# Graph layers on destination rows kept in SBUF, with one fused node stage

## What was changed

Block 2's last stage and all five `attend`/`update_nodes` pairs are replaced by a fused node stage, a fill, and five smaller stages that touch only destination rows.

- `mark_tiles` writes, once, for each tile of 128 edges a 128 x 128 matrix that says which edges share a destination (`seg`), and flags of where segments begin, go on and cross tiles.
- Block 2's sum carries a tag in a column behind each row it scatters: the place of the edge that wrote it. It is zero where no edge points.
- `dense_chain` takes all nodes through block 2's norm and all five layers as if no edge pointed to any, 500 nodes at a time and channel by channel, and writes one table for each layer (6 in all). 100 chunks in six rounds are 600 items.
- `fill_rows` gathers the destination row of each of the 25,088 edge places once into SBUF (`xd`, 100 KB for each partition), and these rows stay there through the layers.
- `attend_rows` gathers only source rows (4 calls a chunk), from the layer's dense table or, where the source is itself a destination, from rows that the layer before appended. It sums messages by a matmul with `seg`, does the layer norm for the 512 places, and stores them in order. Only the last one scatters.
- The tables of indices become tiles of their own, and loops of the new stages are unrolled.

```diff
+def dense_chain(nc, g, x1, agg, ws, bs, ln_g, ln_b):
+    seq = [(pair * 2 * BATCH + half * BATCH + j, r) for pair in range(NCH // (2 * BATCH))
+           for r in range(LASTR + 1) for half in range(2) for j in range(BATCH)]
...
+        @block.tensor
+            def turn(n):
+                for j in range(4):
+                    to = t_ps[:, j * NP:j * NP + NP]
+                    nc.tensor.matmul(to, x1_in[:, c % 3, j, :], two[0:NP, 0:NP], start=True, stop=False,
+                                     skip_group_check=True)
+                    t = nc.tensor.matmul(to, agg_in[:, c % 3, j, 0:D], g.ident[0:NP, 0:NP], start=False, stop=True,
+                                         skip_group_check=True)
+            def project(n):
...
+                    t = nc.tensor.matmul(to, wc[:, r - 1, :], x_of(n), start=True, stop=True)
+            def measure(n):
+                for j in range(4):
+                    i = (n % BATCH) * 4 + j
+                    t = nc.tensor.matmul(st_ps[0:NP, i:i + 1], sq[:, n % 2, j * NP:j * NP + NP],
+                                         g.mean_col[:, 0:1], start=True, stop=True)
+            def spread(n):
+                for j in range(4):
+                    t = nc.tensor.matmul(rb_ps[:, j * NP:j * NP + NP], rstd[:, b % 2, i:i + 1].to_broadcast([NP, P]),
+                                         g.ident[0:NP, 0:NP], start=True, stop=True)
+            def put(n):
+                for j in range(4):
+                    t = nc.tensor.transpose(o_ps[0:NP, n % 2, j, :], x[:, j * NP:j * NP + NP], g.ident[:, :])
...
+            for n in range(NSEQ + LQ + 2):
+                if n < NSEQ:
+                    project(n)
+                if 0 <= n - 1 < NSEQ:
+                    measure(n - 1)
+                if (m := lookahead(n, FIRSTR, 1)) is not None:
+                    turn(m)
+                if (m := lookahead(n, LASTR, 1)) is not None:
+                    pre(m)
+                if 0 <= n - LQ < NSEQ:
+                    spread(n - LQ)
+                if 0 <= n - LQ - 2 < NSEQ:
+                    put(n - LQ - 2)
...
+        @block.scalar
+            def square(n):
+                    nc.scalar.activation(y_sb[:, n % YR, :], x, ACT.Identity, bias=bc[:, r - 1:r])
+                    nc.scalar.activation(sq[:, n % 2, :], x, ACT.Square, bias=bc[:, r - 1:r]).then_inc(squared, 1)
+            def gelu(n):
+                nc.scalar.activation(x, x, ACT.Gelu, bias=gb[:, 1, r - 1:r], scale=gb[:, 0, r - 1:r]
+            def copy_out(n):
+                if n % 2:
+                    return
+                nc.scalar.activation(out_rows[:, n % 4, :, 0:D], o_ps[0:NP, 0, :, :], ACT.Copy
+                                     ).then_inc(o_copied[0], 1)
...
+        @block.vector
+            def scale(n):
+                nc.vector.tensor_tensor(to, y_sb[:, n % YR, :], rb_ps[:, 0:CHUNK], ALU.mult).then_inc(scaled, 1)
+            def keep(n):
+                    nc.vector.tensor_tensor(xb[:, c % SLOTS, :], x_of(n), u_sb[:, n % 3, :], ALU.add
+            def copy_out(n):
+                if n % 2 == 0:
+                    return
+                nc.vector.tensor_copy(out_rows[:, n % 4, :, 0:D], o_ps[0:NP, 1, :, :]).then_inc(o_copied[1], 1)
...
+def attend_rows(nc, g, layer, table, source, wq, bq, wk, bk, wv, bv, ws, bs, ln_g, ln_b, rows_out, nodes_out):
...
+            for n in range(STEPS):                         # TensorE, one step
+                    for u in range(U):                     # c = n - 2
+                        t = nc.tensor.matmul(sc_ps[:, i:J:ST], query[:, u * P:u * P + P], g.heads[:, 0:D:HD],
+                    nc.tensor.matmul(q_ps[:, :], w_sb[:, 1, :], g.xd[:, c * C:c * C + C], start=True,
+                    nc.tensor.matmul(k_ps[:, :], w_sb[:, 0, :], xs[:, c % XR, :], start=True,
+                    for u in range(U):                     # c = n - LM
+                        t = nc.tensor.matmul(st_ps[:, r * U + u:r * U + u + 1], sq[:, u * P:u * P + P],
+                    for u in range(U):                     # c = n - LG
+                        t = nc.tensor.matmul(g_ps[:, u * P:u * P + P], message[:, u, :], seg[:, c % 2, u * P:u * P + P],
+                    nc.tensor.matmul(y_ps[:, :], w_sb[:, 3, :], g.xd[:, c * C:c * C + C], start=True, stop=False)
+                    nc.tensor.matmul(y_ps[:, :], g.ident[:, :] if last else g.center[:, :], agg[:, :], start=False,
+                    for u in range(U):                     # c = n - LV
+                        t = nc.tensor.matmul(v_ps[:, u, :], xs[:, c % XR, u * P:u * P + P], w_sb[:, 2, :], start=True,
+                    for u in range(U):                     # c = n
+                        t = nc.tensor.transpose(t_ps[:, u * P:u * P + P], rows[:, n % 2, u, 0:D], g.ident[:, :])
+                    for u in range(U):                     # c = n - LC
+                        t = nc.tensor.matmul(rb_ps[:, u * P:u * P + P], rstd[:, b % 2, i:i + 1].to_broadcast([P, P]),
+                    for u in range(U):                     # c = n - LO
+                        t = nc.tensor.transpose(t_ps[:, u * P:u * P + P], x[:, u * P:u * P + P], g.ident[:, :])
...
-        update_nodes(nc, g, "g", TWICE, h[0], g.agg_d, h[1])
...
-            attend(nc, g, f"h{n}", h[at], wq[n], bq[n], wk[n], bk[n], wv[n], bv[n], g.agg_d)
...
-                update_nodes(nc, g, f"i{n}", CONV, h[at], g.agg_d, h[to], bias=bs[n], ws=ws[n], gain=ln_g[n],
...
+        sum_segments(nc, g, "f", h0, SAME_D, SRC_D, OUT_D, g.agg_d, tagged=True)
+        dense_chain(nc, g, h0, g.agg_d, ws, bs, ln_g, ln_b)
+
+        with nc.sbuf_tensor("xd", [P, EP], F32) as g.xd:
+            fill_rows(nc, g, g.table[0])
+            for n in range(LAYERS):
+                final = n == LAYERS - 1
+                attend_rows(nc, g, n, g.table[n], g.index(SRC_D) if n == 0 else g.redirect, wq[n], bq[n], wk[n],
```

More of the change, by code:

```diff
@@ L52, with index, value @@
 assert EP % F == 0 and T % U == 0 and NC % 2 == 1 and NG % 2 == 0 and NP * RP == N
-SRC_D, DST_D, OUT_D, OUT_HE, WEIGHT, HE_S, OUT_S, CNT_D, CNT_S = range(9)
+SRC_D, DST_D, OUT_D, OUT_HE, HE_S, OUT_S, WEIGHT, CNT_D, CNT_S = range(9)
 NCOL = 9
+EARLY = (OUT_HE, HE_S, OUT_S, CNT_D, CNT_S)
 SAME_D, SAME_S, PENALTY = range(3)
 class Program:
-    pass
+    def index(self, k):
+        return self.indices[k][:, :]
+    def value(self, k):
+        return self.values[k][:, :]
 def chunks(eng, body):
@@ L122, in constants @@
     g.heads = sb("heads", [P, P], F32)
-    g.col = sb("col", [P, NCOL, T], F32)
-    g.idx = sb("idx", [P, NCOL, T], I32)
+    g.indices = {k: sb(f"index{k}", [P, T], I32) for k in (SRC_D, DST_D, OUT_D)}
+    g.values = {WEIGHT: sb("weights_d", [P, T], F32)}
+    g.center = sb("center", [P, P], F32)
+    g.mean_col = sb("mean_col", [P, 1], F32)
+    g.head_rows = sb("head_rows", [J, P], F32)
+    g.tile_sel = sb("tile_sel", [J, ST], F32)
+    g.go_all = sb("go_all", [P, T], F32)
+    g.rec = sb("rec", [P, 2], I32)
+    g.redirect = sb("redirect", [P, T], I32)
     with ExitStack() as ctx:
@@ L129, in constants @@
         ident_done = sem("ident_done")
+        heads_done = sem("heads_done")
+        half_sel = ctx.enter_context(nc.sbuf_tensor("half_sel", [J, 2, ST], F32))
         block = ctx.enter_context(nc.Block())
@@ L139, in _ @@
                 nc.vector.memset(g.heads[s, s], 1.0).then_inc(all_done, 1)
-            dve.wait_ge(all_done, HEADS)
+            nc.vector.memset(g.mean_col[:, :], 1.0 / D)
+            nc.vector.memset(g.head_rows[:, :], 1.0).then_inc(set_up, 1)
+            dve.wait_ge(ident_done, 1)
+            nc.vector.tensor_scalar(g.center[:, :], g.ident[:, :], -1.0 / D, None, ALU.add)
+            tiles = g.ident[0:J, 0:J].rearrange("j (h t) -> j h t", h=HEADS)
+            nc.vector.tensor_tensor(half_sel[:, :, :], tiles[:, 0:2, :], tiles[:, 2:4, :], ALU.add).then_inc(all_done, 1)
+            dve.wait_ge(all_done, HEADS + 1)
+            nc.vector.tensor_tensor(g.tile_sel[:, :], half_sel[:, 0, :], half_sel[:, 1, :], ALU.add
+                                    ).then_inc(all_done, 1)
+            dve.wait_ge(all_done, HEADS + 2)
         @block.gpsimd
@@ L146, in _ @@
                                     base=0, pattern=[[-1, P]], channel_multiplier=1).then_inc(ident_done, 1)
+            pool.wait_ge(set_up, 3)
+            by_head = g.head_rows[:, :].rearrange("j (h d) -> j h d", h=HEADS)
+            nc.gpsimd.affine_select(out=by_head, in_=by_head, compare_op=ALU.is_ge, fill=0.0, base=0,
+                                    pattern=[[-ST, HEADS], [0, HD]], channel_multiplier=1).then_inc(heads_done, 1)
+            pool.wait_ge(heads_done, 1)
+            nc.gpsimd.affine_select(out=by_head, in_=by_head, compare_op=ALU.is_ge, fill=0.0, base=ST - 1,
+                                    pattern=[[ST, HEADS], [0, HD]], channel_multiplier=-1).then_inc(heads_done, 1)
+            pool.wait_ge(heads_done, 2)
             pool.wait_ge(ident_done, 1)
```

(148 more changed lines are left out.)

1289 lines of the change are left out of this document (1020 added, 269 removed).

## What the kernel has to compute

```python
def _conv(x, src, dst, Wq, bq, Wk, bk, Wv, bv, Ws, bs):      # N = 50000, H = 4 heads of 32
    q, k, v = ((x @ W + b).reshape(n, H, HD) for W, b in ((Wq, bq), (Wk, bk), (Wv, bv)))
    alpha = jnp.sum(q[dst] * k[src], axis=-1) / jnp.sqrt(HD)
    amax = jax.ops.segment_max(alpha, dst, num_segments=n)
    ex = jnp.exp(alpha - amax[dst])
    denom = jax.ops.segment_sum(ex, dst, num_segments=n)
    msg = v[src] * (ex / (denom[dst] + 1e-16))[:, :, None]
    return jax.ops.segment_sum(msg, dst, num_segments=n).reshape(n, H * HD) + x @ Ws + bs

x = layernorm(x + segment_sum(x[src], dst) + x)               # block 2: 2x + sum
res = x; h = x
for i in range(4):
    h = gelu(layernorm(_conv(h, ...i), ln_g[i], ln_b[i])) + h
x = layernorm(x + gelu(_conv(h, ...4)))                       # block 3
```

## Baseline

| what | value |
|---|---|
| time, median of 3 | 10079.12 us (10071.9 to 10083.86) |
| the profiled execution's own time | 10079.92 us |
| its span | 10078.2 us |
| granted TensorE clock, mean | 0.68 of full speed |
| PE busy | 3946.2 us (39%) |
| PE weight loads busy | 2759.5 us (27%) |
| DVE busy | 4953.1 us (49%) |
| ACT busy | 2944.6 us (29%) |
| POOL busy | 7392.6 us (73%) |
| HBM read and written | 713.83 MB and 402.57 MB |

### Its profile

How to read it: one execution, slowest core, us unless ns; L and a number is a source line. 1 busy time by engine, 2 the same in 40 slices (tenths; PEclk the granted TensorE clock), 3 DMA queues, 4 the chain that set the end, 5 groups by cost and what they waited for, 6 DMA issues and landing times. The chain is left out here.

```text
span 10078.2 us, 88451 instructions
## 1 busy us (share of the span) xinstructions
PE 3946.2 (39%) x16909; PEld 2759.5 (27%) x16909; DVE 4953.1 (49%) x11537; ACT 2944.6 (29%) x7064; POOL 7392.6 (73%) x7425
## 2 busy tenths in 40 slices
PE   0221122210011255574555555565555745566220
PEld 0221112110010133352334433343333533344220
DVE  8211111114613655595556855587555965556229
ACT  1111111113402511273114621165112731146006
POOL 0577777777876777697777977788776977744779
PEclk9655555555555577797778877787777977788555
DMA  0333422226624622372225622274223722268239
GB/s 22 96 110 109 115 71 61 60 64 168 191 64 149 220 59 59 102 211 73 59 59 151 177 58 59 56 198 130 60 59 89 211 85 60 59 181 260 64 82 276
DMA packets 461499, 1118.45 MB, mean 111 GB/s; under 512 B 132886, under 2 KB 206680, under 8 KB 461352
## 3 DMA queue, kind: packets, MB, share of 16 engines
q1 hardware_dynamic: 292008, 769.77, 26.6%
q0 software_dynamic: 169344, 347.16, 12.7%
HBM read 713.83 MB, written 402.57 MB: 111 GB/s over the span
## 5 line engine op out<-in xcount | busy, mean ns | idle before, releaser
L866 POOL DMA_INDIRECT h2rows<-h,h2source_rows x392 | 391.2, 998 | 130.4 <-issue 111.2
L866 POOL DMA_INDIRECT h3rows<-h,h3source_rows x392 | 391.1, 998 | 130.4 <-issue 112.8
L866 POOL DMA_INDIRECT h4rows<-h,h4source_rows x392 | 388.0, 990 | 130.3 <-issue 111.8
L866 POOL DMA_INDIRECT h1rows<-h,h1source_rows x392 | 388.7, 991 | 129.2 <-issue 110.1
L866 POOL DMA_INDIRECT h0rows<-h,h0source_rows x392 | 388.2, 990 | 129.1 <-issue 109.2
L665 PE MATMUL fturned<-ident,frows 128*128 128x128 f32 x196 | 54.6, 433 | 695.7 <-DMA frows<-h,fsource_rows 695.7
L898 PE MATMUL h0t_src<-ident,h0rows 128*128 128x128 f32 x196 | 54.1, 430 | 625.1 <-DMA h0rows<-h,h0source_rows 625.1
L711 DVE TENSOR_TENSOR_SCAN ctotal<-csame,ctotal,cmessage 128x512 f32<-128x512 bf16 x48 | 61.6, 1284 | 449.2 <-ACT cmessage L735 449.2
L711 DVE TENSOR_TENSOR_SCAN atotal<-asame,atotal,aturned 128x512 f32<-128x512 bf16 x48 | 61.4, 1280 | 433.9 <-PE aturned L665 433.9
L637 POOL DMA_INDIRECT he<-cdone,ctarget_rows x196 | 222.0, 1133 | 62.2 <-issue 59.0
L711 DVE TENSOR_TENSOR_SCAN btotal<-bsame,btotal,bturned 128x512 f32<-128x512 bf16 x48 | 61.4, 1280 | 419.3 <-PE bturned L665 419.3
(11 more groups left out here) (515 smaller groups left out, 18775.9 us busy)
## 6 DMA issues: line engine op xcount, KB each, us to landing
agg_s<-azero SPq DMA_DIRECT2D x50, 500.0 KB
agg_d<-bzero SPq DMA_DIRECT2D x50, 500.0 KB
enode<-in_x SPq DMA_DIRECT2D x50, 448.0 KB
eagg_in<-agg_s SPq DMA_DIRECT2D x50, 448.0 KB
h<-eresult SPq DMA_DIRECT2D x50, 448.0 KB
gnode<-h SPq DMA_DIRECT2D x50, 448.0 KB
gagg_in<-agg_d SPq DMA_DIRECT2D x50, 448.0 KB
h<-gresult SPq DMA_DIRECT2D x50, 448.0 KB
```

The source lines that it names most:

```text
L866: nc.gpsimd.indirect_dma_start(out=rows[:, par, k, u, :], out_offset=None, in_=table, in_offset=bass.IndirectOffsetOnAxis(ap=source_rows[: ...
```

## Timing with the edit

The edit cost 3.6% of the run time.

The changed kernel takes 10439.58 us (median of 4, 10433.68 to 10445.81) against 10075.51 us before on the same chips: 1.0362 times as long, 95% interval 1.0344 to 1.038. It is slower by 364 us; 9,820 was forecast.

A forecast was written before the change was run, and what follows sets the result against it. GpSimd and streaming bound the old block (6,030 us), TensorE the new: node stage 2,250, attention 3,120, fill 260, marking 150, together 5,780, 250 less. Hence 9,820 us, 9,300 to 10,450 in 8 cases of 10.

The forecast's parts named there:

- old block 6,030, new block 5,780: Replaced block: attend stages about 3,950 us plus node stages 2,080; its replacement sums to 5,780 us, 250 less.
- marking the tiles: Added work of marking the tiles, put at 150 us in the new block's sum.
- fill: The fill ahead of the new attention stages, put at 260 us.
- The fused node stage is bound by TensorE: Fused node stage: projection, spreads, thin products and turns take 3.3 us, 600 times, plus 300 us for first and last rounds.
- as TensorE takes over from DMA: Fused node stage: fusion cuts bytes but gains nothing, since TensorE becomes the bound instead of DMA; 2,250 us.
- A chunk of an attention stage takes 10 us of TensorE: New attention stages: TensorE work 10 us a chunk, 11.2 with stalls; 49 chunks and pipeline ends make 610 us.
- the clock rises: New block: clock should rise with the busier TensorE, as the last old node stage's 1.00 shows; no separate size given.
- The last attention stage costs 70 us more than the others: Last attention stage put at 680 us, against 610 for each of the others.
- The strongest way to the other side: New attention stages: in-order steps stall across engines, 14 us a chunk, 700 us more, near 10,500; slower overall had 0.31.

## Looking back

### Why the prediction was wrong

The forecast was 9,820 us, a gain of 250 us, from "old block 6,030, new block 5,780". The old block is 6,097 us by its stage starts. The new one, with marking and 7 us of set-up, is 6,464 us. The terms of the new block, as they were put and as they came out:

| term | forecast | measured |
|---|---|---|
| marking the tiles | 150 | 106 |
| fused node stage | 2,250 | 2,521 |
| fill | 260 | 263 |
| four attention stages | 4 x 610 | 4 x 649 |
| last attention stage | 680 | 972 |

Of the 617 us between the forecast and the 10439.6 us measured, the fused node stage holds 271 and the five attention stages 448 (156 in the four equal ones, 292 in the last); the fill and the set-up add 10, and marking and the old block, both misjudged, take 111 back.

**The main cause of the measured loss against the kernel before is the fused node stage's transfers over 125 partitions.** Where they are under way they run at 126 to 129 GB/s and a third of the DMA engines. With them cut into 112 and 13 partitions, as the kernel before has them, the kernel took 10198.3 us for 10439.6, and the node stage 2,271 us for 2,521. The second cause is GpSimd's order in the last attention stage: with only the scatters of a chunk put behind the gathers of the next the kernel took 10344.4 us, and the stage 850 us for 972. With both it took 10084.7 us, a tie with the kernel before (1.0004, 0.9995 to 1.0014). So these two carry the loss, and the rest of the change is an exchange: what GpSimd's calls and HBM traffic gave back, TensorE and its waits took. The gain of 250 us that was forecast does not come even then, since the attention stages stay longer than forecast.

*The fused node stage is bound by TensorE, 3.3 us an item and 300 us of ends, so 2,250 us* (600 times 3.3 and 300 are 2,280). With cut transfers it was 2,271 us, and the sum came near that kernel, in part by luck: there an inner item took TensorE 3.04 us where no wait fell into it (from 4501.83 to 4504.87), and 111 us of idle time that the sum left out made up for it. The step that failed is "as TensorE takes over from DMA": the new transfers were put at nothing in the sum, without a reason, though the old stages reach their 352 and 320 GB/s with transfers of 112 and 13 partitions and the new one has 125 in each. TensorE stood idle for 178 us ahead of freshly loaded rows, and the slower clock behind each gap cost 92 us more. With three of the four products that spread the reciprocal roots left out, the node stage got 209 us shorter with the slow transfers and 260 with the cut ones, of 401 us of products: TensorE bounds the cut stage mostly, but not alone.

*A chunk of an attention stage takes 10 us of TensorE, with stalls 11.2, and the clock rises.* This failed in its sizes: 649 us a stage, not 610. TensorE was busy for 543 of 650 us, 11 us for each of 49 chunks, at a granted clock of 0.84 and not 1.00. The clock rose from the 0.72 of the old attend stages but no further. TensorE has short idle times in nearly every step; the 107 idle microseconds are mostly waits for VectorE's softmax and root steps. The Trainium skill, page "TensorE: Matmul & The Clock Gate", section "What's actually happening", holds that the clock has only a half and a full level and that activity releases the full one. Stretches of 10 us in the second of these stages have 1.00 where TensorE was busy throughout (69 passes) and 0.53 behind a stretch with 2.4 us of idle time (30 passes), so the trace agrees, though not every stretch with idle time is followed by a low one. That TensorE's passes set the time of these stages was wrong too: on top of both edits, with 1,470 passes (six a chunk) left out, the kernel became 37 us slower. What bounds them is most likely the order of steps over several engines, which the forecast named as the risk; no run shows which step ends last.

*The last attention stage costs 70 us more than the others.* It cost 323 more. The forecast gave no working for the 70. Four scatters and four gathers (10 us), and the landing of the rows, stood one behind the other between the end of one step and the middle of the next, and TensorE waited 122 us for gathered rows. After the reorder 7 us of that were left, and 128 us of waiting for the chain gelu, addition, centring product inside the step; the stage then cost 198 us more than the others.

*The strongest way to the other side: stalls make a chunk of the attention stages take 14 us for 11.2, the five stages 700 us more, the end near 10,500.* This came true in part: the five stages took 3,568 us for the 3,120 forecast, 448 of the 700 us. With the ends included the four equal stages took 13.2 us a chunk, where the forecast has 12.4, and the last 19.8 for 13.9. That the end came within 60 us of 10,500 is luck, since the node stage's 271 us, from transfers that this rival did not hold, filled the gap.

### What to carry to other kernels

Read the partition count of every new transfer against the one it replaces: bytes saved are worth little if the rest moves through a third of the engines. When work moves to an engine that is in order with others, price the step as a chain from its last producer to its next consumer, and put calls that only drain results behind those that feed the next step. Where leaving work out gains less than that work was worth, or nothing, a second limit stands close by; leave the same work out once more with that limit removed, as was done here with the cut transfers.

### What the runs showed that was not expected

- Transfers of 125 partitions with 2 KB for each ran at 126 to 129 GB/s; cut into 112 and 13, with the same 2 KB, they reached 256 in slices of 2 us, and the old ones of 112, with 4 KB, 352 over 60 us.
- Gaps of 5 us in TensorE's work were paid one and a half times: taking out 158 us of them took 92 us of slower passes with it.
- The mean length of a pass overstates what leaving it out saves, as passes overlap: the four spreading products show 1.14 us and the next group starts 0.97 us behind their start; one alone shows 0.47 us and the next starts after 0.30. Leaving out three saves 0.67 us, not the 0.87 of six mean lengths.
- With the same waits a stage took 30 us longer in one profiled run, at a granted clock of 0.77 for 0.81.
- Fewer passes can be slower: 37 us more with 132 us less of products in four of the five stages. Why is open.
